# A three-layer decoder on one core: biases of q, k and v taken out of TensorE's sums, three steps of the pipeline moved

## The chip, the cores and the metric

The kernel runs on one core of a Trainium2 chip. Its engines are TensorE (PE in the profile, with its weight loads as PEld), VectorE (DVE), ScalarE (ACT), GpSimd (POOL) and the queue of the transfers, SyncE (SP). The metric is the time on the device in microseconds (us), the median of several executions; less is better.

## What is computed

The input x has 64 blocks of 128 tokens with 512 numbers each, in float32. Three layers run one after the other, each followed by a layer norm over the 512 numbers of a token (`x = _layernorm(x + layer(x))`):

```python
# 1 attention between the 16 heads (of 32 numbers each) of one token
q, k, v = (rope(x @ Wq.T + bq), rope(x @ Wk.T + bk), x @ Wv.T + bv)   # rope: of q and k
att = softmax(einsum('bshd,bstd->bsht', q, k) / sqrt(32), axis=-1)
layer = swapaxes(einsum('bsht,bstd->bshd', att, v), 1, 2).reshape(B, S, E) @ Wo.T + bo
# 2 mLSTM over a block, with k = v = ctx; log_D from the gates (of [q, k, v]), by cumulative sums
C = (q @ k.T / sqrt(32)) * exp(log_D - max_log_D);  h = C @ v / normalizer;  layer = head norm of h * ln_scale
# 3 eight experts, of which each token takes the one with the highest gate
gate = sigmoid(slope * (score - center));  sel = argmax(gate)
layer = (1 - gate_sel) * x + gate_sel * (bias_sel + degen_sel @ (update_sel @ (x - debias_sel)))
```

In layer 1 the heads of one token meet only each other, and q and k of a token are turned by the same angles, which cancels in the scores, so the kernel leaves the turning out. It takes two tokens at a time, in blocks of 32 by 32 with a mask. The biases bq, bk and bv are added before anything else is done with the products.

## The kernel before

A tile is one block of 128 tokens; there are 64. The kernel is a software pipeline written out by hand: `step(a)` of every engine issues the parts of seven tiles at once, of the newest one `a` and of the older ones `b` to `g` (one to six tiles back). Each engine runs its own `step` in its own order and meets the others only in semaphores. Ten steps are written out, then a loop runs 26 times over two steps each, and the last steps are written out again. In the program every semaphore counts tiles, so `upto(t, n)` means "done for the tile n before t".

The parts that the change touches, by the engine's order within a step:

- **PE.** `p_xT` (transposes of x), `m_gate`, `a_S` (the 128 small products of the scores, L440, after four products of a mask, L434), `m_HT`, `p_q`, `m_H`, `m_cT`, `m_aT`, `x_Y`, `a_O` (128 small products, L454), `p_v`, `x_x2T`, `a_proj`, `p_k`, `m_QK`, `m_x1T` (transposes of x1), `x_F` (experts' product), `x_LT`. A `product` is eight products with the high parts of the operands (L386, L387) and four with a low part (L389), each 128 by 128 by 512. Ahead of those of q, k and v stands `bias` (L382), one bfloat16 product of ones with three rows that hold the bias in parts. `a_S` waits for all four `m_C` of DVE.
- **PSUM.** q and the experts' product share bank 4; bank 5 takes most transposes; k, the transposes of x2, LT and Y share bank 6; v and the gates bank 7.
- **DVE.** In order: `m_gsum`, `a_max`, `a_sub`, `m_scan` (M), `a_sum`, `a_rec`, `r_stats`, `p_QT`, `a_PT`, `x_choose`, `r_norm`, `x_y3`, `r_var`, `r_x2`, `a_low`, `x_stats`, then `x_gate`, which ends with L1087 (g_key), L1095 and L1097 (L); `a_r1` (r1, L990, waits for the projection), `a_stats`, `a_x1` (x1, L1001), `p_KT` (L929), four `m_C` (L1024), `x_shift`, `p_low`.
- **ACT.** Copies out of PSUM, exponentials and roots; `p_xT` (x_high, L617) opens its step, `m_x1T` (L649) closes it. `m_Dx` follows the landing of M, which SP writes to memory and reads back spread over the partitions.
- **POOL.** `r_r2` of tile d (L852: r2 + x1) opens its step, then three masks `m_mask` (L825, tiles of Dx), `p_xres` (L816: the residual + bo), `a_scale` (L820), `x_score`, `r_nn`, `m_c1`, the fourth mask, `r_y` (L840) and `r_y2` (L847) of tile c, and `x_nm` (L875). A POOL step begins in time when DVE and ACT are about two thirds through theirs.
- **SP.** `store_v` writes v to memory, and `load_VG` reads it back in the order that `a_O` wants; the queue is in order.

Before the first step, SP loads the biases, 2 KB each, into one partition, DVE splits them in three bfloat16 parts (`w_split`), and PE runs 68 products of ones to keep busy.

Of the kernel before, what the change touches and what calls it, by code (L numbers as in the profile page):

```python
# [27 lines left out]
P = 128  # L28
# [28 lines left out]
WARM = 68  # L57
# [47 lines left out]
def bass_decoder(nc, x, ctx, wq, wk, wv, wo, bqkv, bo, rope, ident, mask_l, mask_r, head_rows,  # L105
                 w_gate, b_gate, ln_scale, w_expert, debias, degen, expert_rows, out):
    with ExitStack() as stack:
# [8 lines left out]
        bias3 = sb("bias3", [P, 3 * E], BF16)  # L116
        bias_mid = sb("bias_mid", [1, 3 * E], BF16)
# [111 lines left out]
        once = """first_in const_in lowo_set bias_step prod_set shift_ps scale_set  # L229
            shift_set pads_set high_set low_set center_set mean_set""".split()  # L230
        each = """xT_ps xhigh_sb xlow_sb q_ps k_ps v_ps QT_sb KT_sb v_sb xres_sb
# [9 lines left out]
        four = "Dx_sb Dm_sb C_sb w_in".split()  # L241
# [10 lines left out]
        bias_in = [t[0:1, :] for t in (y3[0], y3[1], yo)]  # L252
        bias_rest = [t[0:1, :] for t in (x1[0], x1[1], x2[0])]

        firsts = [(id_sb[:], ident), *[(bias_in[n], bqkv[:, n * E:(n + 1) * E]) for n in range(3)]]
# [7 lines left out]
        FIRST_IN = 16 * len(firsts)  # L263
# [33 lines left out]
        def _(sp):  # L297
# [24 lines left out]
            def store_v(t):  # L322
                sp.wait_ge(s.v_sb, upto(t))
                sp.dma_start(v_dram[t.parity()], v_sb[:]).then_inc(s.v_out, 16)
# [12 lines left out]
            for dst, src in firsts:  # L337
                sp.dma_start(dst, src).then_inc(s.first_in, 16)
            for n in (0, 2, 1):
                load_weight(n)  # L340
            load_x(Tile(1))
# [31 lines left out]
        def _(pe):  # L373
# [7 lines left out]
            def bias(b, n):  # L381
                mm(bank[b][:], ones_bf[:], bias3[:, n * E:(n + 1) * E], start=True, stop=False)  # L382

            def product(b, high, low, n, first):
                for c in range(CH):
                    mm(bank[b][:], high[:, c, :], w_high[n][:, c, :], start=first and c == 0, stop=False)  # L386
                    mm(bank[b][:], high[:, c, :], w_low[n][:, c, :], start=False, stop=False)  # L387
                for c in range(CH):
                    last = mm(bank[b][:], low[:, c, :], w_high[n][:, c, :], start=False, stop=c == CH - 1)  # L389
                return last  # L390
# [8 lines left out]
            def p_q(t):  # L399
                if begins(t, 0):  # L400
                    pe.wait_ge(s.low_set, 1)
                    pe.wait_ge(s.bias_step, 5)
                pe.wait_ge(s.xlow_sb, upto(t))
                edge(pe, t, (s.xhigh_sb, 0), (s.QT_sb, 1), (s.fn1_sb, 5))
                bias(4, 0)
                product(4, x_high, x_low, 0, False).then_inc(s.q_ps, 1)

            def p_k(t):
                if begins(t, 0):
                    pe.wait_ge(s.low_set, 3)  # L410
                    pe.wait_ge(s.bias_step, 15)
                if begins(t, 3):
                    pe.wait_ge(s.shift_set, 1)
                pe.wait_ge(s.x2T_sb, upto(t, 4))
                edge(pe, t, (s.xhigh_sb, 0), (s.xlow_sb, 0), (s.Hs_sb, 3), (s.y3_sb, 6), (s.LT_sb, 6))
                bias(6, 1)
                product(6, x_high, x_low, 1, False).then_inc(s.k_ps, 1)

            def p_v(t):
                if begins(t, 0):  # L420
                    pe.wait_ge(s.low_set, 2)
                    pe.wait_ge(s.bias_step, 10)
# [108 lines left out]
            def x_F(t):  # L531
                pe.wait_ge(s.x2T_sb, upto(t))
                pe.wait_ge(s.QT_sb, upto(t, -4))
                edge(pe, t, (s.KT_sb, -4))
                for c in range(CH):
                    last = mm(bank[4][:, 0:NW], x2T[:, c, :], wx_sb[:, c, :], start=(c == 0), stop=(c == CH - 1))  # L536
                last.then_inc(s.F_ps, 1)

            def x_LT(t):
                pe.wait_ge(s.L_sb, upto(t))  # L540
                pe.wait_ge(s.KT_sb, upto(t, -5))
                edge(pe, t, (s.Hs_sb, -2), (s.y3_sb, 1), (s.x2T_sb, -1))
# [7 lines left out]
            def x_constants():  # L550
                pe.wait_ge(s.prod_set, 3)
                pe.wait_ge(s.KT_sb, 3)
# [5 lines left out]
            for _ in range(WARM):  # L558
                mm(bank[5][:, 0:P], ones_bf[:], ones_bf[:], start=True, stop=True)
            pe.wait_ge(s.center_set, 12)  # L560
            pe.wait_ge(s.first_in, FIRST_IN)

            def step(a):
# [11 lines left out]
                if b.real():  # L575
                    a_S(b)
                if d.real():
# [27 lines left out]
                if f.real():  # L605
# [703 lines left out]
```

## Time and profile before

| | |
|---|---|
| runs | 1588.48, 1593.91, 1596.02 us; median 1593.91 |
| profiled execution | 1595.41 us, of which the span from the first to the last instruction is 1593.7 |
| busy | PE 1518.9 us (95%), PEld 1199.6 (75%), DVE 1323.9 (83%), ACT 946.1 (59%), POOL 697.1 (44%) |
| chain that ended last | PE 92%, DVE 3%, issue 3%, ACT 1%, DMA 1% |
| DMA | 174.71 MB, mean 110 GB/s |

The profile shows one execution. Each instruction has a start and a duration; matmuls overlap, and their ends are modelled, so the distance from start to start tells more of PE than the durations. DVE and ACT overlap neighbours by up to a tenth of a microsecond as well. A line can be that of a helper that several parts call, so the names of the tiles written and read tell which part it is.

### The profile page before, as it was taken

How to read it: one execution, taken by the hardware profiler on the slowest of the kernel's cores; microseconds unless marked ns; L12 is line 12 of the kernel's file. 1: busy time of each engine (PE TensorE's matmuls, PEld its weight loads, DVE VectorE, ACT ScalarE, POOL GpSimd, SP SyncE). 2: the span in 40 equal slices, each digit the busy share in tenths (PEclk: the TensorE clock that was granted, in tenths of full speed). 3: DMA queues.
4: the chain of work that ended last, by engine and by line, in shares of the span. 5: the costliest groups of instructions: out<-in, count | busy, mean ns of one | idle time of the engine just before them, and what ended most of it. 6: DMA issues, size and time to landing. Idle time of an engine off the chain costs nothing.

```text
span 1593.7 us, 67946 instructions
## 1 busy us (share of the span) xinstructions
PE 1518.9 (95%) x27404; PEld 1199.6 (75%) x27404; DVE 1323.9 (83%) x3273; ACT 946.1 (59%) x2897; POOL 697.1 (44%) x1039
## 2 busy tenths in 40 slices
PE   6889999999999999999999999999999999999974
PEld 4667777777777777777777777777777778777752
DVE  6466888788888888888888888888888888888865
ACT  3354656556656665665666566566656656665652
POOL 2133435445534544543454454445445534544541
PEclk8999999999999999999999999999999999999965
DMA  6233333333333433433343333334333333433310
GB/s 205 82 98 86 115 115 108 103 110 119 115 110 106 132 102 107 122 113 111 106 130 103 106 123 113 112 106 132 103 113 114 118 108 105 132 103 118 90 62 33
DMA packets 195143, 174.71 MB, mean 110 GB/s; under 512 B 141887, under 2 KB 143551, under 8 KB 186890
## 3 DMA queue, kind: packets, MB, share of 16 engines
q1 hardware_dynamic: 195082, 173.87, 36.1%
q8 instruction: 42, 0.69, 0.2%
q14 instruction: 19, 0.16, 0.0%
HBM read 139.76 MB, written 34.08 MB: 109 GB/s over the span
## 4 chain that ended last, share of the span: by engine, by line
PE 92%; DVE 3%; issue 3%; ACT 1%; DMA 1%; SPq 0%; POOL 0%; DVEq 0%; POOLq 0%; ACTq 0%
PE bank L386 15%; PE bank L387 15%; PE bank L389 15%; PE bank L378 8%; PE quad L440 5%; PE quad L454 5%; PE bank L513 4%; PE bank L548 4%; PE quad L501 4%; PE bank L483 4%; PE bank L536 4%; PE quad L523 4%; PE bank L382 4%; PE quad L434 1%; PE bank L494 1%
## 5 line engine op out<-in xcount | busy, mean ns | idle before, releaser
L820 POOL TENSOR_TENSOR ex<-ex,w_rec 128x512 f32<-128x512 f32 x64 | 67.2, 1050 | 585.2 <-DVE w_rec L964 585.2
L679 ACT ACTIVATE Dx<-Mb,a_col 128x128 f32<-128x128 f32 x1024 | 319.5, 391 | 2.6 <-DMA Mb<-m_rows 2.4
L825 POOL TENSOR_SCALAR_AFFINE_SELECT Dx<-Dx 128x512 f32<-128x512 f32 x256 | 157.2, 637 | 71.2 <-ACT Dx L679 71.2
L1024 DVE SCALAR_TENSOR_TENSOR Dx<-quad,Dx 128x512 f32<-128x512 f32 x256 | 158.1, 677 | 5.4 <-POOL Dx L825 3.1
L721 ACT ACTIVATE ln<-ve 128x1 f32<-128x1 f32 x192 | 38.3, 199 | 202.8 <-DVE ve L985 202.8
L649 ACT ACTIVATE x1T<-bank 128x512 f32<-128x512 f32 x64 | 38.3, 599 | 151.2 <-PE bank L378 151.2
L386 PE MATMUL bank<-wv_high,x_high 128*128 128x512 f32 x256 | 115.4, 451 | 1.8 <-issue 1.8
L386 PE MATMUL bank<-wq_high,x_high 128*128 128x512 f32 x256 | 115.8, 452 | 0.0
L454 PEld LDWEIGHTS quad<-PT,VG 32*32 32x32 f32 x8192 | 74.9, 103 | 52.0 <-issue 51.3
L386 PE MATMUL bank<-wk_high,x_high 128*128 128x512 f32 x256 | 113.9, 445 | 0.0
L386 PE MATMUL bank<-wo_high,O_high 128*128 128x512 f32 x256 | 106.1, 414 | 0.0
L387 PE MATMUL bank<-wv_low,x_high 128*128 128x512 f32 x256 | 103.8, 406 | 0.0
L387 PE MATMUL bank<-wq_low,x_high 128*128 128x512 f32 x256 | 103.5, 404 | 0.0
L387 PE MATMUL bank<-wk_low,x_high 128*128 128x512 f32 x256 | 101.7, 397 | 0.0
L387 PE MATMUL bank<-wo_low,O_high 128*128 128x512 f32 x256 | 100.1, 391 | 0.0
L1001 DVE TENSOR_SCALAR x<-r,mv,rs 128x512 f32<-128x512 f32 x64 | 66.0, 1032 | 32.5 <-ACT rs L724 32.5
L378 PE MATMUL bank<-id_sb,x 128*128 128x128 f32 x512 | 82.4, 284 | 10.7 <-DVE x2sq L1056 7.4
L990 DVE TENSOR_TENSOR r<-bank,xr 128x512 f32<-128x512 f32 x64 | 44.3, 692 | 53.8 <-PE bank L389 53.8
L513 PE MATMUL bank<-Dx,c 128*32 128x128 f32 x2048 | 74.0, 284 | 15.1 <-issue 6.3
L454 PE MATMUL quad<-PT,VG 32*32 32x32 f32 x8192 | 82.7, 200 | 5.6 <-issue 4.3
L816 POOL TENSOR_TENSOR xr<-xr,bo_sb 128x512 f32<-128x512 f32 x64 | 87.3, 1364 | 0.1
L980 DVE BATCH_NORM_STATS2 st<-r 128x6 f32<-128x512 f32 x128 | 85.3, 667 | 2.2
(164 smaller groups left out, 4350.8 us busy)
## 6 DMA issues: line engine op xcount, KB each, us to landing
Mb<-m_rows SPq DMA_DIRECT2D x64, 1024.0 KB, 4.7
xb<-in_x SPq DMA_DIRECT2D x256, 64.0 KB
cb<-in_ctx SPq DMA_DIRECT2D x64, 256.0 KB, 2.7
xr<-in_x SPq DMA_DIRECT2D x64, 256.0 KB, 2.9
v_rows<-v_sb SPq DMA_DIRECT2D x64, 256.0 KB, 2.7
VG<-v_rows SPq DMA_DIRECT2D x64, 256.0 KB, 3.9
out_dram<-yo SPq DMA_DIRECT2D x64, 256.0 KB, 2.8
Dx<-in_wq SPq DMA_DIRECT2D x4, 256.0 KB, 3.6
```

The source lines that it names most:

```text
L378: last = nc.tensor.transpose(dst[:, c * P:(c + 1) * P], src[:, c * P:(c + 1) * P], id_sb[:])
L386: mm(bank[b][:], high[:, c, :], w_high[n][:, c, :], start=first and c == 0, stop=False)
L387: mm(bank[b][:], high[:, c, :], w_low[n][:, c, :], start=False, stop=False)
L389: last = mm(bank[b][:], low[:, c, :], w_high[n][:, c, :], start=False, stop=c == CH - 1)
L440: last = mm(quad[32 * c:32 * c + 32, w, 32 * v:32 * v + 32], QT[rows, cols], KT[rows, cols], start=False, stop=True, skip_group_check=True ...
L454: last = mm(quad[32 * w:32 * w + 32, c, 32 * v:32 * v + 32], VG[rows, w, v, :], PT[rows, w, v, :], start=True, stop=True, skip_group_check ...
L513: last = mm(bank[7][32 * j:32 * j + 32, n * P:(n + 1) * P], c1[t.parity()][:, 4 * n + j, :], Dx[t.parity()][:, j, n, :], start=True, stop= ...
L679: last = go(Dx[t.parity()][:, j, n, :], Mb[t.parity()][:, h, :], ACT.Exp, bias=a_col[t.parity()][:, h:h + 1], scale=-1.0)
L816: tt(xr[t.parity()][:], xr[t.parity()][:], bo_sb[:], ALU.add).then_inc(s.xres_sb, 1)
L825: nc.gpsimd.affine_select(Dx[t.parity()][:, j], Dx[t.parity()][:, j], compare_op=ALU.is_ge, fill=0.0, base=0, pattern=[[0, CH], [1, P]], c ...
L980: nc.vector.bn_stats(st[:], r[:]).then_inc(st_sem, 1)
L1024: stt(out=Dx[t.parity()][:, j], in0=quad[:, j, :].rearrange("p (c n) -> p c n", n=P), scalar=float(D) ** -0.5, in1=Dx[t.parity()][:, j], o ...
```

## The change

- **q and k.** The biases are loaded as full 128 by 512 tiles (`bias_bc`). ACT copies bq (scaled) and later bk into bank 4 (`p_seed_q`, `p_seed_k`), and the products of q and k, both in bank 4 now, add to what lies there. The two `bias` products are gone. `p_seed_q` is the first part of ACT's step and waits for KT of the tile before; `p_seed_k` stands after `r_sq` and waits for QT of its own tile.
- **v.** Its `bias` product is gone too. POOL adds bv in place, `p_vb`, as the first part of its step; `store_v` waits for that.
- **Experts.** `x_F` and `x_shift` use bank 6. `x_LT` moves on PE from the end of a step to behind `a_S` of the next, and on ACT to behind `a_exp`.
- **POOL.** `r_r2` moves up to directly behind `r_y2` of the same tile. `p_xres` waits for KT of its tile.
- **Start.** The splitting of the biases is gone, and PE runs 117 products of ones, into bank 4.

```diff
-            def bias(b, n):
-                mm(bank[b][:], ones_bf[:], bias3[:, n * E:(n + 1) * E], start=True, stop=False)
 ...
             def p_q(t):
                 pe.wait_ge(s.xlow_sb, upto(t))
-                edge(pe, t, (s.xhigh_sb, 0), (s.QT_sb, 1), (s.fn1_sb, 5))
-                bias(4, 0)
+                pe.wait_ge(s.seedq_sb, upto(t))
+                edge(pe, t, (s.xhigh_sb, 0))
                 product(4, x_high, x_low, 0, False).then_inc(s.q_ps, 1)
 ...
             def p_k(t):
-                pe.wait_ge(s.x2T_sb, upto(t, 4))
-                bias(6, 1)
-                product(6, x_high, x_low, 1, False).then_inc(s.k_ps, 1)
+                pe.wait_ge(s.seedk_sb, upto(t))
+                product(4, x_high, x_low, 1, False).then_inc(s.k_ps, 1)
 ...
             def p_v(t):
-                bias(7, 2)
-                product(7, x_high, x_low, 2, False).then_inc(s.v_ps, 1)
+                product(7, x_high, x_low, 2, True).then_inc(s.v_ps, 1)
 ...
         # PE, step
                 if b.real():
                     a_S(b)
+                if g.real():
+                    x_LT(g)
 ...
                 if e.real():
                     x_F(e)
-                if f.real():
-                    x_LT(f)
 ...
         # ACT
+            def p_seed_q(t):
+                act.wait_ge(s.KT_sb, upto(t, 1))
+                go(bank[4][:], bias_bc[0][:], ACT.Copy, scale=float(D) ** -0.5).then_inc(s.seedq_sb, 1)
+            def p_seed_k(t):
+                act.wait_ge(s.QT_sb, upto(t))
+                go(bank[4][:], bias_bc[1][:], ACT.Copy).then_inc(s.seedk_sb, 1)
 ...
         # POOL
             def p_xres(t):
+                pool.wait_ge(s.KT_sb, upto(t))
 ...
+            def p_vb(t):
+                pool.wait_ge(s.v_sb, upto(t))
+                pool.wait_ge(s.acol_sb, upto(t, 2))
+                tt(v_sb[:], v_sb[:], bias_bc[2][:], ALU.add).then_inc(s.vb_sb, 1)
 ...
             def step(a):
-                if d.real():
-                    r_r2(d)
+                if a.real():
+                    p_vb(a)
 ...
                     r_y(c)
                     r_y2(c)
+                    r_r2(c)
                 if f.real():
                     x_nm(f)
```

## Rows read from the trace of the kernel before

**Rows 1.** Busy time in one stretch: PE, PEld, DVE, ACT, POOL, then clock, DMA.

```profile
1000.00:1200.00 200.00, 198.81 (x3775) 157.90 (x3773) 175.39 (x435) 126.21 (x390) 91.10 (x137) 1.00 0.37 112
```

**Rows 2.** Timeline of PE (start, us, engine, line, out<-in, count), step that ends at 815.85.

```profile
801.68 0.39 PE L382 MATMUL bank<-bias,ones_bf 128*128 128x512 bf16 x1
...
802.14 0.40 PE L387 MATMUL bank<-wv_low,x_high 128*128 128x512 f32 x1
...
805.07 0.48 PE L386 MATMUL bank<-wo_high,O_high 128*128 128x512 f32 x1
805.39 0.39 PE L387 MATMUL bank<-wo_low,O_high 128*128 128x512 f32 x1
...
815.85 1.29 PE L440 MATMUL quad<-KT,QT 32*32 32x32 f32 x128
```

**Rows 3.** The same view: the scores of the step before and of the step after.

```profile
792.31 1.29 PE L440 MATMUL quad<-KT,QT 32*32 32x32 f32 x128
...
838.84 1.29 PE L440 MATMUL quad<-KT,QT 32*32 32x32 f32 x128
```

**Rows 4.** Timeline of DVE in that step; in brackets idle time before and what ended it.

```profile
806.99 0.29 DVE L1095 TENSOR_SCALAR L<-g_key,g_kmax,g_max 128x8 f32<-128x8 f32 x1
...
808.11 0.69 DVE L990 TENSOR_TENSOR r<-bank,xr 128x512 f32<-128x512 f32 x1 [0.57 <-PE bank L389]
...
810.51 1.63 DVE L1001 TENSOR_SCALAR x<-r,mv,rs 128x512 f32<-128x512 f32 x1 [0.51 <-ACT rs L724]
812.07 1.06 DVE L929 STREAM_TRANSPOSE KT<-bank 128x512 f32<-128x512 f32 x1
812.98 2.45 DVE L1024 SCALAR_TENSOR_TENSOR Dx<-quad,Dx 128x512 f32<-128x512 f32 x4
```

**Rows 5.** Timeline of POOL in the same step.

```profile
805.44 1.29 POOL L847 TENSOR_TENSOR r<-r,lns_sb 128x512 f32<-128x512 f32 x1
807.26 0.34 POOL L875 TENSOR_SCALAR nm<-mv,rs 128x1 f32<-128x1 f32 x1 [0.52 <-ACT rs L724]
807.56 1.30 POOL L852 TENSOR_TENSOR r<-r,x 128x512 f32<-128x512 f32 x1
808.80 1.82 POOL L825 TENSOR_SCALAR_AFFINE_SELECT Dx<-Dx 128x512 f32<-128x512 f32 x3
810.58 1.28 POOL L816 TENSOR_TENSOR xr<-xr,bo_sb 128x512 f32<-128x512 f32 x1
```

**Rows 6.** Timeline of an earlier step: x1 and the POOL instruction that starts after it.

```profile
271.30 0.55 DVE L1001 TENSOR_SCALAR x<-r,mv,rs 128x512 f32<-128x512 f32 x1 [0.51 <-ACT rs L724]
271.45 1.53 POOL L816 TENSOR_TENSOR xr<-xr,bo_sb 128x512 f32<-128x512 f32 x1
```

**Rows 7.** Timelines of DVE and POOL around the first tile's L.

```profile
146.94 1.15 DVE L1095 TENSOR_SCALAR L<-g_key,g_kmax,g_max 128x8 f32<-128x8 f32 x1
148.12 0.23 DVE L1097 TENSOR_TENSOR L<-fz,L 128x64 f32<-128x64 f32 x1
...
146.76 1.29 POOL L847 TENSOR_TENSOR r<-r,lns_sb 128x512 f32<-128x512 f32 x1
148.13 1.36 POOL L852 TENSOR_TENSOR r<-r,x 128x512 f32<-128x512 f32 x1
```

**Rows 8.** Timeline of ACT: instructions behind the places of the two new copies.

```profile
801.25 0.21 ACT L706 ACTIVATE f_e<-f_v 128x8 f32<-128x8 f32 x1 [0.59 <-POOL f_v L869]
...
814.54 0.60 ACT L617 ACTIVATE x_high<-bank 128x512 fp32r<-128x512 f32 x1 [1.05 <-PE bank L378]
```

**Rows 9.** Timelines of SP, POOL and PE: the first tile's v on its way to O.

```profile
29.72 0.45 SPq L324 DMA_DIRECT2D v_rows<-v_sb  x1
...
33.90 0.38 SPq L330 DMA_DIRECT2D VG<-v_rows  x1
...
35.69 1.27 POOL L816 TENSOR_TENSOR xr<-xr,bo_sb 128x512 f32<-128x512 f32 x1
...
41.34 1.28 PE L454 MATMUL quad<-PT,VG 32*32 32x32 f32 x128 [1.64 <-issue]
```

More of the change, by code:

```diff
@@ L56 @@
 PEEL = 10
-WARM = 68
+WARM = 117
 class Tile:
@@ L115, in bass_decoder @@
         w_low = [sb(f"w{n}_low", [P, CH, E], F32R) for n in "qkvo"]
-        bias3 = sb("bias3", [P, 3 * E], BF16)
-        bias_mid = sb("bias_mid", [1, 3 * E], BF16)
+        bias_bc = [sb(f"bias_{n}", [P, E]) for n in "qkv"]
         ones_bf = sb("ones_bf", [P, P], BF16)
@@ L240, in bass_decoder @@
             ve3_sb ln3_sb rs3_sb nm3_sb yo_sb""".split()
-        four = "Dx_sb Dm_sb C_sb w_in".split()
+        four = "Dx_sb Dm_sb C_sb w_in b_in".split()
         two = "x_in c_in r_in mb_in v_in".split()
@@ L336, in _ @@
             load_x(Tile(0))
-            for dst, src in firsts:
-                sp.dma_start(dst, src).then_inc(s.first_in, 16)
+            sp.dma_start(id_sb[:], ident).then_inc(s.first_in, 16)
             for n in (0, 2, 1):
                 load_weight(n)
+                sp.dma_start(bias_bc[n][:], bqkv[:, n * E:(n + 1) * E].broadcast_to([P, E])).then_inc(s.b_in[n], 16)
             load_x(Tile(1))
@@ L379, in transposes @@
                 return last
-            def bias(b, n):
-                mm(bank[b][:], ones_bf[:], bias3[:, n * E:(n + 1) * E], start=True, stop=False)
             def product(b, high, low, n, first):
                 for c in range(CH):
-                    mm(bank[b][:], high[:, c, :], w_high[n][:, c, :], start=first and c == 0, stop=False)
-                    mm(bank[b][:], high[:, c, :], w_low[n][:, c, :], start=False, stop=False)
+                    mm(bank[b][:], high[:, c, :], w_high[n][:, c, :], start=first and c == 0, stop=False, skip_group_check=True)
+                    mm(bank[b][:], high[:, c, :], w_low[n][:, c, :], start=False, stop=False, skip_group_check=True)
                 for c in range(CH):
-                    last = mm(bank[b][:], low[:, c, :], w_high[n][:, c, :], start=False, stop=c == CH - 1)
+                    last = mm(bank[b][:], low[:, c, :], w_high[n][:, c, :], start=False, stop=c == CH - 1,
+                              skip_group_check=True)
                 return last
@@ L532, in x_F @@
                 pe.wait_ge(s.x2T_sb, upto(t))
-                pe.wait_ge(s.QT_sb, upto(t, -4))
-                edge(pe, t, (s.KT_sb, -4))
                 for c in range(CH):
-                    last = mm(bank[4][:, 0:NW], x2T[:, c, :], wx_sb[:, c, :], start=(c == 0), stop=(c == CH - 1))
+                    last = mm(bank[6][:, 0:NW], x2T[:, c, :], wx_sb[:, c, :], start=(c == 0), stop=(c == CH - 1))
                 last.then_inc(s.F_ps, 1)
@@ L557, in _ @@
             pe.wait_ge(s.center_set, 2)
-            for _ in range(WARM):
-                mm(bank[5][:, 0:P], ones_bf[:], ones_bf[:], start=True, stop=True)
+            for n in range(WARM):
+                last = mm(bank[4][:, n % 4 * P:(n % 4 + 1) * P], ones_bf[:], ones_bf[:], start=(n == 0), stop=True,
+                          skip_group_check=True)
+            last.then_inc(s.warm_ps, 1)
             pe.wait_ge(s.center_set, 12)
-            pe.wait_ge(s.first_in, FIRST_IN)
+            pe.wait_ge(s.first_in, 16)
             def step(a):
@@ L755, in step @@
                 if a.real():
+                    p_seed_q(a)
                     p_xT(a)
@@ L768, in step @@
                     a_exp(b)
+                if g.real():
+                    x_LT(g)
                 if e.real():
@@ L938, in p_KT @@
                 edge(dve, t, (s.S_ps, 1))
-                turn(KT, 6, "p (g n h)").then_inc(s.KT_sb, 1)
+                turn(KT, 4, "p (g n h)").then_inc(s.KT_sb, 1)
             def p_low(t):
```

56 lines of the change are left out of this document (22 added, 34 removed).

## The prediction

> **What bounds the kernel now.** I read the busy time by stretches first. In the middle of the run PE is busy for 198.81 of 200 us at the full clock, 2.4 GHz [rows 1], and DVE for 175 of the 200. The chain that ended last says the same of the whole run, 92% PE (the table of the profile). So an instruction taken from PE is worth its time as long as nothing else becomes late, and DVE, at 88%, is the first to ask about. The second view is the time from the scores of one step to those of the next: 815.85 - 792.31 = 23.54 us, and then 22.99 [rows 2, 3], 46.53 for the two steps of the loop's body. Two steps with the same work differ by 0.55, so something besides PE decides the longer one. The third view, the timeline of DVE, shows what. x1 takes 1.63 us in the long step [rows 4], and 0.55 in another [rows 6]. In the long one POOL's addition to the residual starts 0.07 after x1 and ends at 811.86 [rows 5], and x1 ends 0.28 later, at 812.14. In the other, POOL's instruction starts 0.15 after x1 and is itself the longer one, 1.53 instead of 1.28 [rows 5, 6]. So the two engines exclude each other here: x1 is first if the other starts at least 0.15 after it, and last if 0.07. Behind x1 stand KT and the four C, to 815.43, and the scores start 0.42 after that [rows 2, 4]. This is a second chain, almost as long as PE's.
>
> **The change on PE.** A bias product and the first two starts behind it: from 801.68 to 802.14, 0.46 for two products, 0.23 each [rows 2]. The product of the projection has no bias; from its first start to its second 0.32 pass, as its weights aren't loaded ahead [rows 2]. So without a bias, v and q, which stand behind small products as this one stands behind transposes, win between 0.46 - 0.32 = 0.14 and 0.23 each, and k, which stands behind large products, 0.23. I take 0.14 for q and v, since the projection is the nearest row: 0.14 + 0.14 + 0.23 = 0.51 a step, at most 0.69. LT only moves, from ahead of the next x to behind the scores; it is one product of 128 columns, so it costs less than the 0.23 of one with 512, and it is taken away in one place and added in the other. PE's own step would be 46.53 / 2 - 0.51 = 22.75, or less, as the long step also holds a wait for C.
>
> **On ACT** two copies of 128 by 512 are new. The nearest row, a copy out of PSUM, is 0.60 [rows 8]; I know no row of one into PSUM and allow 0.5 to 0.8. The copy for k falls into the 0.59 ahead of f_e, the one for q into the 1.05 ahead of x_high, in which ACT waits for PE [rows 8]. KT, for which the second waits, ends at 813.13 and x_high starts at 814.54 [rows 4, 8], so it fits; I cost both at nothing. Without that cover the copy for k would push O_high, and by it the projection, by up to 0.8 a step.
>
> **On POOL** vb is a 128 by 512 addition, 1.28 [rows 5], ahead of three masks, which take 1.82 together [rows 5]. POOL has room. The residual's addition goes behind KT, so it no longer meets x1. But now two other things meet. First, r2 goes directly behind r_y2. L (L1095) starts 0.26 after r_y2's end: 806.99 against 806.73 [rows 4, 5]. r2 starts 0.08 after the end of the instruction that it waits for (148.13 against 148.05, [rows 7]), so L will be issued with r2 running. What that does is in the trace: for the first tile L was issued 0.18 after r_y2 had started, and took 1.15 instead of 0.29, to 148.09, just behind r_y2's end at 148.05 [rows 4, 7]. So L ends with r2: r2 runs from 806.81 to 808.10, L1095 to 808.13, L1097 0.03 later for 0.23, to 808.39 [rows 5, 7]. The addition r1 stands behind L on DVE. It started at 808.11, released by the projection [rows 4]; now it starts at about 808.31 (DVE's instructions may start 0.07 ahead of the end of the one before, as KT does, [rows 4]), while the projection is earlier by the 0.28 of q and v. From there x1 follows in 2.40, as before (810.51 - 808.11, [rows 4]): at 810.71.
>
> The Trainium skill, page "SBUF — State Buffer", section "Who interferes with whom", gives the rule for it: DVE and GpSimd share a port pair as an exclusive lock, held for a whole instruction, and not the shape but who issues first decides who waits. The trace agrees in the 1.15 of L and the 1.63 of x1.
>
> Second, x1 now meets the masks. POOL after r2: nm for 0.34, vb for 1.28, three masks [rows 5]. From the end of one to the start of the next it is between -0.04 (807.60 to 807.56, [rows 5]) and +0.08 [rows 7]. With -0.04 everywhere: nm 808.06 to 808.40, vb 808.36 to 809.64, masks from 809.60; the third starts 1.82 - 0.64 = 1.18 later, at 810.78, and ends at 811.42. It starts 0.07 after x1: x1 loses, and ends at 811.70. With +0.08 at the boundary of the loop's body, where branches stand and which one of two steps has, the third mask starts at 810.90, 0.19 after x1: x1 wins, behind the second mask, which ends at 810.95, and ends at 811.23.
>
> **The sum of a step**, from the scores at 792.31. C ends 3.29 after x1's end and the scores start 0.42 later [rows 2, 4]. Where x1 loses: 811.70 + 3.71 = 815.41, so 23.10. Where it wins: 814.94, so 22.63, below PE's 22.75. To both I add 0.05 for LT behind the scores, which pushes O and O_high less q's share (0 to 0.23 of it, less 0.14; the chain from M to POOL may hide it all): 23.15 and 22.8. If each happens in one of two steps, the mean is 22.98 against 23.27: 0.29 x 52 steps of the loop = 15 us. The written-out steps in front and behind have the same parts with fewer neighbours; I allow 2 us there.
>
> **The start.** Biases spread over all partitions come behind each weight on SP's queue, and x_high waits for the first of them; the splitting goes, so k of the first tile comes some us earlier. But vb of the first tile stands behind POOL's preparations, where now the first residual starts, 35.69; it ends at 36.97, so v is stored 7.2 later than at 29.72 [rows 9]. It was read back from 33.90 on, which would be 41.1, and O started at 41.34 [rows 9]. So the first O is late by 0 to 7.2; with the landing still to come I take 3. The 49 further products of ones fall into time in which PE waits for weights. Behind a later store_v on SP stand loads for later tiles, with a step to spare.
>
> **The total:** 1593.7 - 15 - 2 + 3 = 1580 of span. The profiled execution has 1.7 around its span and is 1.5 above the median of the runs, which cancels: **1580**.
>
> **Rivals.** (1) x1 loses in both steps: 23.15, 0.12 x 52 = 6, less 3 for the start and more 1 in the other steps: 1590. For it: the margin at 0.07 is known to lose, and no row lies between it and 0.15. If ACT's copies or LT cost up to 0.25 a step more, it comes to 1603. (2) x1 wins in both, or L isn't held: PE's 22.75 is the bound, (23.27 - 22.75) x 52 = 27, and 1 more net elsewhere: 1568; with 0.23 for each bias it would be 9 less. For it: PE's bound now. Against it: L's 1.15. (3) Slower: L is held twice. L1097 has two operands in SBUF; if vb has started when it asks, it waits for vb as well, until 809.64. Then r1 starts at 809.8 instead of 808.31, x1 at 812.2, with no mask left; it ends at 812.75, and the scores start at 816.46, a step of 24.15 and 24.2 with the 0.05: 0.93 x 52 = 48, 1643. It decides on whether vb starts before L1097, at 808.16; by the sum above nm stands between them, and vb starts at 808.36. Against it: with r2 starting 0.01 after it, L1097 still took 0.23 [rows 7]. By the same section of the skill's page on SBUF, two SBUF inputs of DVE do contend with a POOL instruction that reads SBUF; the trace's 0.23 shows only the case in which DVE was first.
>
> **How the numbers follow.** Mixed as forecast 0.40 (1572 to 1588 with the bounds), rival 1 0.33 (1586 to 1606), rival 2 0.16 (1558 to 1574), rival 3 0.11. A measurement of this kernel can tell about 0.5%, 8 us, from no change. Faster by more, below 1586: 0.37 + 0.16 + 0.03 = 0.56; slower by more, above 1602: 0.11 + 0.08 = 0.19; the rest 0.25. The range 1563 to 1606 leaves out rival 3 and the low end of rival 2.
>
> **What would show it.** L1095 at about 1.15 in nearly all steps, not 0.29, and r1 no longer released by the projection; x1 between 0.5 and 1.1 and never beside the residual; the scores 22.8 and 23.15 apart in turn; f_e and x_high starting on time behind the copies; the first O near 44. The forecast is wrong if L stays at 0.29, if L1097 grows beyond 0.3, or if O_high starts late behind the copy for k.

## The result, and the profile after

The changed kernel takes 1594.8 us (median of 20 runs, 1589.9 to 1604.3) against 1591.5 of the kernel before (20 runs beside them): ratio 1.0024, 95% interval 1.0013 to 1.0035. The interval lies above 1, so by these runs the change costs some 3 us; by the bound of 0.5% that the prediction set for a measurement of this kernel that is no change, where 1580, faster by 14, had been forecast. The profiled execution has a span of 1595.1 us.

Of the page after, the first row gives the busy time of the engines, the second the chain of work that ended last:

```profile
PE 1492.2 (94%) x27261; PEld 1191.4 (75%) x27261; DVE 1342.5 (84%) x3256; ACT 1006.1 (63%) x3025; POOL 769.5 (48%) x1103
...
DVE 49%; PE 30%; issue 14%; ACT 3%; POOL 3%; DMA 1%; DVEq 1%; SPq 0%; POOLq 0%; ACTq 0%
```

PE lost 27 us of work, and the chain, 92% PE before, is now half DVE: the work was taken from PE, and DVE became late. One step of the loop shows where. First PE, from the scores of one step to those of the next (start, duration, in brackets the idle time and what ended it):

```profile
819.71 1.29 PE L426 MATMUL quad<-KT,QT 32*32 32x32 f32 x128
...
842.63 0.24 PE L420 MATMUL quad<-pair_r,pair_l 32*128 32x128 bf16 x4 [0.40 <-DVE Dx L1034]
842.80 1.29 PE L426 MATMUL quad<-KT,QT 32*32 32x32 f32 x128
```

Then DVE in that step, the lines that answer to [rows 4]:

```profile
834.43 1.14 DVE L1105 TENSOR_SCALAR L<-g_key,g_kmax,g_max 128x8 f32<-128x8 f32 x1
835.61 0.26 DVE L1107 TENSOR_TENSOR L<-fz,L 128x64 f32<-128x64 f32 x1
835.79 0.68 DVE L1000 TENSOR_TENSOR r<-bank,xr 128x512 f32<-128x512 f32 x1
...
838.17 0.91 DVE L1011 TENSOR_SCALAR x<-r,mv,rs 128x512 f32<-128x512 f32 x1 [0.51 <-ACT rs L722]
839.01 1.05 DVE L939 STREAM_TRANSPOSE KT<-bank 128x512 f32<-128x512 f32 x1
839.92 2.46 DVE L1034 SCALAR_TENSOR_TENSOR Dx<-quad,Dx 128x512 f32<-128x512 f32 x4
```

And POOL beside it, which answers to [rows 5]:

```profile
832.89 1.29 POOL L856 TENSOR_TENSOR r<-r,lns_sb 128x512 f32<-128x512 f32 x1
834.26 1.29 POOL L861 TENSOR_TENSOR r<-r,x 128x512 f32<-128x512 f32 x1
835.53 0.26 POOL L884 TENSOR_SCALAR nm<-mv,rs 128x1 f32<-128x1 f32 x1
835.75 1.29 POOL L844 TENSOR_TENSOR v_sb<-v_sb,bias_v 128x512 f32<-128x512 f32 x1
837.00 1.81 POOL L827 TENSOR_SCALAR_AFFINE_SELECT Dx<-Dx 128x512 f32<-128x512 f32 x3
840.29 1.27 POOL L818 TENSOR_TENSOR xr<-xr,bo_sb 128x512 f32<-128x512 f32 x1 [1.49 <-DVE KT L939]
```

L asks while r2 runs and ends with it; x1 starts with the third mask, which ends at 838.81, and ends 0.27 after it, at 839.08. In the loop this holds in every step, not in every second one (minimum, median and maximum in ns of x1, from 400 to 1500 us):

```profile
L1011 DVE TENSOR_SCALAR x<-r,mv,rs x48: 899/912/922, 399.3 to 1485.4; 128x512 f32<-128x512 f32 x48
```

So the step is 23.11 us, where it was 23.27 on the mean of the two in [rows 2, 3] and 23.22 over the whole loop before, in which a few of the long steps are only 23.07. From the scores of tile 13 to those of tile 62 the changed kernel gains 5.6 us on the kernel before. But the scores of tile 13 come 7.1 us later in it, 357.7 against 350.6, and that is the second half of the result: in these two profiles the steps in front of the loop, with its first turn, lose what the loop gains.

### The profile page after: what moved, and what is told of

Its sections match the earlier page's. It is cut to its first block, busy times and chain, and to the rows that moved or that the text cites. A ratio compares the mean times of both kernels' runs of the same rounds, so it can differ in the third digit from the quotient of the medians.

```text
span 1595.1 us, 67800 instructions
## 1 busy us (share of the span) xinstructions
PE 1492.2 (94%) x27261; PEld 1191.4 (75%) x27261; DVE 1342.5 (84%) x3256; ACT 1006.1 (63%) x3025; POOL 769.5 (48%) x1103
## 4 chain that ended last, share of the span: by engine, by line
DVE 49%; PE 30%; issue 14%; ACT 3%; POOL 3%; DMA 1%; DVEq 1%; SPq 0%; POOLq 0%; ACTq 0%
DVE Dx L1034 7%; DVE st L990 6%; PE quad L426 5%; PE bank L378 5%; DVE L L1105 4%; PE bank L379 4%; PE bank L381 4%; DVE g_key L1097 3%; DVE h_ve L1052 3%; PE bank L532 3%; PE bank L499 3%; DVE r L1000 2%; DVE O_low L984 2%; PE quad L509 2%; PE bank L373 2%
## 5 line engine op out<-in xcount | busy, mean ns | idle before, releaser
L818 POOL TENSOR_TENSOR xr<-xr,bo_sb 128x512 f32<-128x512 f32 x64 | 81.6, 1275 | 94.2 <-DVE KT L939 94.2
L378 PE MATMUL bank<-wq_high,x_high 128*128 128x512 f32 x256 | 110.0, 430 | 10.2 <-DVE wq_low L1163 9.4
L378 PE MATMUL bank<-wv_high,x_high 128*128 128x512 f32 x256 | 111.6, 436 | 2.1 <-issue 1.5
L378 PE MATMUL bank<-wk_high,x_high 128*128 128x512 f32 x256 | 101.9, 398 | 0.0
L844 POOL TENSOR_TENSOR v_sb<-v_sb,bias_v 128x512 f32<-128x512 f32 x64 | 82.9, 1295 | 12.9 <-ACT v_sb L621 12.6
L426 PE MATMUL quad<-KT,QT 32*32 32x32 f32 x8192 | 82.9, 200 | 4.1 <-issue 4.1
L856 POOL TENSOR_TENSOR r<-r,lns_sb 128x512 f32<-128x512 f32 x64 | 82.7, 1292 | 5.0
```

The lines of the kernel that those rows point to most:

```text
L426: last = mm(quad[32 * c:32 * c + 32, w, 32 * v:32 * v + 32], QT[rows, cols], KT[rows, cols], start=False, stop=True, skip_group_check=True ...
L818: tt(xr[t.parity()][:], xr[t.parity()][:], bo_sb[:], ALU.add).then_inc(s.xres_sb, 1)
L844: tt(v_sb[:], v_sb[:], bias_bc[2][:], ALU.add).then_inc(s.vb_sb, 1)
L856: tt(r2[:], r2[:], lns_sb[:], ALU.mult).then_inc(s.y2_sb, 1)
```

## Experiments: what sets the step of the loop

Each is the changed kernel with the edit shown, unless it says otherwise.

**nm ahead of r2.** The first POOL instruction behind r_y2 is then not one that DVE's L can meet.

```diff
                     r_y2(c)
-                    r_r2(c)
                 if f.real():
                     x_nm(f)
+                if c.real():
+                    r_r2(c)
```

> The changed kernel with one swap on POOL: nm of the finished tile ahead of the sum r2. In the changed kernel r2 begins at 13.2 us after the scores' end, L begins at 13.4 and takes 1.14 instead of 0.29, and r1 begins 0.43 after the projection's end. With nm first, r2 runs from about 14.0 to 15.3, vb to 16.6, the three masks to 18.4. Theory (DVE's operations from SBUF to SBUF wait for the POOL operation under way, and that sets the step): L takes 0.29, r1 starts at the projection's end (about 14.4), x1 asks at about 16.8 while the first mask runs (16.6 to 17.2). If x1 waits for that mask alone it ends at 17.4 to 17.7, 0.35 to 0.65 earlier than now: PE's own work then sets the step, 22.75 instead of 23.1, and the time is 12 to 18 us below the changed kernel's. If x1 waits for all three masks it ends at 18.6, 0.6 later than now: 23.6 a step, and 25 to 30 us more. Rival (the step is set by something else, as the transfers of v or PE's order): L gets shorter and the time stays within 3 us.

1574.1 us, ratio to the kernel before 0.9875 (0.9851 to 0.9899). DVE and POOL in one step:

```profile
851.30 0.29 DVE L1106 TENSOR_SCALAR L<-g_key,g_kmax,g_max 128x8 f32<-128x8 f32 x1
...
852.28 0.69 DVE L1001 TENSOR_TENSOR r<-bank,xr 128x512 f32<-128x512 f32 x1 [0.43 <-PE bank L381]
854.68 0.60 DVE L1012 TENSOR_SCALAR x<-r,mv,rs 128x512 f32<-128x512 f32 x1 [0.51 <-ACT rs L722]
...
854.36 2.00 POOL L827 TENSOR_SCALAR_AFFINE_SELECT Dx<-Dx 128x512 f32<-128x512 f32 x3
```

L is back at 0.29, and r1 is released by the projection again. x1 starts during the first mask and goes in between it and the second: the three masks take 2.00 instead of 1.81. Over the loop x1 takes 0.55 to 0.86, 0.65 in the median. The step is 22.60 (mean of tiles 13 to 61), and PE is busy in 599.34 of the 600 us from 600 to 1200, with no wait in the profile. The theory holds, in its first branch, and PE's bound is lower than I had put it.

**The third mask behind x1.** A useless sum of 128 by 8 carries the wait.

```diff
                     m_mask(c, 1)
+                    after_x1(b)      # waits for x1 of tile b, then tt(idle, ...) of 128x8
                     m_mask(c, 3)
```

> The changed kernel, but the third mask waits until x1 of the following tile is done, with a useless sum of 128x8 on POOL ahead of it (about 0.2 us) that carries the wait. L stays held (1.14). Theory (x1 is late because the third mask starts with it, and each step of the loop pays that): x1 takes 0.55 to 0.6 instead of 0.91, ends 0.3 earlier in every step, the fourth product C follows 0.3 earlier, and the step goes from 23.1 to PE's 22.75 to 22.8: 15 to 18 us below the changed kernel's time, though POOL has more to do. Rival (the step is set elsewhere): x1 gets shorter and the time stays within 3 us. Third possibility: the third mask, now up to 18.6, delays the fourth C product, and the time grows.

1576.1 us, 0.9894 (0.9875 to 0.9913). More work on POOL, and 18.7 us less. x1 takes 0.546 in the median, L still 1.14, and the step is 22.73.

**v's bias on 16 columns** (the rest of v's bias is left out).

```diff
-                tt(v_sb[:], v_sb[:], bias_bc[2][:], ALU.add).then_inc(s.vb_sb, 1)
+                tt(v_sb[:, 0:16], v_sb[:, 0:16], bias_bc[2][:, 0:16], ALU.add).then_inc(s.vb_sb, 1)
```

> The changed kernel, but v's bias is added to 16 of its 512 columns alone (the rest of v's bias is left out): POOL's sum vb shrinks from 1.29 to about 0.2 us and the three masks run 1.1 us earlier, from about 14.95 to 16.8 after the scores' end, clear of x1 at 17.15. L stays held. Theory: x1 takes 0.55 to 0.6 in both steps, the step is PE's 22.75 to 22.8, and the time is 15 to 18 us below the changed kernel's: the place of vb on POOL, 0.3 us a step through x1, is what ate the gain. Rival (step set elsewhere): within 3 us. If the start's loss comes from the late first addition of v's bias and not from PE's code, the lead of the scores at tile 13 does not move, since the first addition is late by its wait and not by its length.

1575.0 us, 0.9899 (0.9875 to 0.9923); the step is 22.74. Two ways of parting x1 from the third mask, one with more and one with less work, give the same step: the meeting was the cost. The first experiment, in which L isn't held either, comes 0.13 lower; what makes this 0.13 was not parted.

**nm ahead of r2, and all three masks behind x1.**

```diff
+                    after_x1(b)
                     m_mask(c, 0)
                     m_mask(c, 1)
                     m_mask(c, 3)
```

> The changed kernel with nm ahead of r2 and all three masks behind x1 (a useless sum of 128x8 on POOL carries the wait). Neither L nor x1 has a POOL operation beside it. Theory: L 0.29, r1 at the projection's end, x1 0.55 to 0.6 from about 16.85 in every step, C ends at 20.7 instead of 21.3 after the scores' end, PE waits for nothing, and the step is PE's sum alone, 22.6 to 22.75: 18 to 25 us below the changed kernel's time, and the lowest of the four. Rival (step set elsewhere): within 3 us. A cost that could show: with the masks from 17.5 to 19.4 the first and second C products come first in line behind them.

1601.8 us, 1.0059 (1.0037 to 1.0081): the opposite of what I expected. DVE and POOL in one step:

```profile
860.97 0.55 DVE L1018 TENSOR_SCALAR x<-r,mv,rs 128x512 f32<-128x512 f32 x1 [0.51 <-ACT rs L723]
861.43 1.07 DVE L946 STREAM_TRANSPOSE KT<-bank 128x512 f32<-128x512 f32 x1
863.07 2.48 DVE L1041 SCALAR_TENSOR_TENSOR Dx<-quad,Dx 128x512 f32<-128x512 f32 x4 [0.57 <-POOL Dx L832]
...
861.75 1.81 POOL L832 TENSOR_SCALAR_AFFINE_SELECT Dx<-Dx 128x512 f32<-128x512 f32 x3
```

x1 is free, but C, which takes the quarters in the order 1, 3, 0, 2, waits 0.57 for the second mask in each step, and the step is 23.1 again. A conflict was traded for a wait of the same size; the masks fit between r2 and C only if they run ahead of x1 or around it.

**The kernel before, with the one wait that keeps xres away from x1.**

```diff
             def p_xres(t):
+                pool.wait_ge(s.KT_sb, upto(t))
```

> The kernel before with one wait more: POOL's xres waits for KT, as the change has it, so that it no longer runs beside x1. Then x1 takes 0.55 to 0.6 in both steps of the loop instead of 1.63 and 0.61. Theory (PE's own work sets the step before): the step of PE, 22.6 measured without it in the first experiment and 0.51 more for the three bias products, is 23.1, so it goes from 23.25 to 23.1 at best: 0 to 8 us less, 1584 to 1592. Rival (x1's lateness sets every second step): 22.98 in both steps, 14 us less, 1578, as much as the whole change was to bring.

1578.7 us, 0.9932 (0.9910 to 0.9954): the rival. x1 takes 0.551 in the median instead of 1.63 in every second step, and the step is 23.02. Busy time from 600 to 1200 us, columns as in [rows 1]:

```profile
600.00:1200.00 600.00, 598.02 (x11116) 477.31 (x11109) 520.18 (x1304) 379.18 (x1172) 279.01 (x416) 1.00 0.38 114
```

The profile gives PE no wait in this stretch, so 23.02, and not the mean of 23.27 between two scores, was PE's own step before. With PE full at 22.60 in the first experiment, the change took 0.42 from it. That is not the price of the bias products alone. PE in the kernel before, from where v starts ([rows 2], 801.68) and from k's bias product, each to the next part:

```profile
804.72 0.60 PE L378 MATMUL bank<-id_sb,x 128*128 128x128 f32 x4
...
807.91 0.39 PE L382 MATMUL bank<-bias,ones_bf 128*128 128x512 bf16 x1
...
811.04 1.17 PE L501 MATMUL quad<-x1T,cT 32*128 32x128 f32 x32
```

The same without bias products, in the first experiment:

```profile
823.37 0.50 PE L378 MATMUL bank<-wv_high,x_high 128*128 128x512 f32 x1
...
826.28 0.60 PE L373 MATMUL bank<-id_sb,x 128*128 128x128 f32 x4
...
829.46 0.40 PE L378 MATMUL bank<-wk_high,x_high 128*128 128x512 f32 x1
...
832.35 1.17 PE L487 MATMUL quad<-x1T,cT 32*128 32x128 f32 x32
```

v goes from 3.04 to 2.91 and k from 3.13 to 2.89; by the medians of the loop q gives 0.13, v 0.12 and k 0.24, in sum 0.49. LT in its new place takes some 0.08 of that back: on the mean of the loop it is 1.53 instead of 1.36 from the scores to the products of C and c, and 1.48 instead of 1.57 from x_F to the gates.

## Experiments: what the steps in front of the loop lose

Counting PE's instructions in the order of their starts (weight loads and waits among them), the stops of PE that no wait explains stand at the same numbers in every kernel: 193 plus a multiple of 256. This is one of them, PE of the changed kernel, at instruction 5057 within O:

```profile
164.38 1.20 PE L440 MATMUL quad<-PT,VG 32*32 32x32 f32 x119
168.50 0.34 PE L440 MATMUL quad<-PT,VG 32*32 32x32 f32 x9 [2.92 <-issue]
168.77 0.80 PE L378 MATMUL bank<-wv_high,x_high 128*128 128x512 f32 x1
169.36 0.63 PE L379 MATMUL bank<-wv_low,x_high 128*128 128x512 f32 x1
169.79 0.63 PE L378 MATMUL bank<-wv_high,x_high 128*128 128x512 f32 x1
...
175.22 0.40 PE L378 MATMUL bank<-wo_high,O_high 128*128 128x512 f32 x1
175.45 0.40 PE L379 MATMUL bank<-wo_low,O_high 128*128 128x512 f32 x1
```

119 of the 128 small products run, PE stops for 2.92 us, and after it the products start 0.43 us apart until 172, not 0.23 as from 175 on. The granted clock of this stretch, 150 to 180 us, is 0.89: the stop costs a second time, since the clock is at its lower level, 1.2 GHz, for some us behind it. The page of the changed kernel has 42 transfers, 0.69 MB, in the queue of instructions, so 16 KB each (packets, MB, share of the DMA engines):

```profile
q8 instruction: 42, 0.69, 0.2%
```

They fall on the steps in front of the loop, on its first turn (from 258 to 310 us) and on the steps behind it; in the later turns there are none. So PE's instructions come in pieces of 256, and a stop follows where a cut falls into quick work. That a stop is the wait for a piece, the transfers show: in all 18 traces each of these stops between 36 and 350 us ends 2.2 to 3.0 us after a transfer of 16 KB has started in that queue. The Trainium skill, page "Runtime: NRT & Kernel Launch", section "Instruction fetch mechanics", has the pieces, 16 KB of 256 instructions, and calls a crossing mostly hidden; the traces agree in the 256, and show stops of 0.6 to 3.7 us at seven to ten of the crossings between 36 and 350 us.

**101 warm-up products instead of 117, and 61.** Both move all later cuts.

```diff
-WARM = 117
+WARM = 101      # and 61
```

> The changed kernel with 101 warm-up products instead of 117, which takes 32 instructions out ahead of everything else on PE. In the traces of the kernel before and of the changed kernel the stops of PE in the first twelve steps that no wait explains stand at the same instruction numbers of PE in both, 193 plus a multiple of 256, and they come where the 240 instructions before such a number were worked off in under about 2.2 us (scores, O, the products of C and c). Theory A (PE's instructions come in pieces of 256, and the step they cut decides): the stops move by 32 instructions in the code and stay at 193 plus multiples of 256; worked out from the changed kernel's instruction times, six stops are left instead of eight between 36 and 303 us, 10 us instead of 13. The scores' lead on the kernel before at tile 13, now +7.1 us, falls by 3 us or more as the clock falls less often, and the loop stays at 23.1 a step; the time is 2 to 6 us below the changed kernel's. Theory B (the loss of the first steps comes from the late first O, whose transfer of v waits for POOL): nothing moves but by noise, tile 13 stays at +5 to +9.

1595.0 us, 1.0014 (0.9998 to 1.0029). The cuts stayed at 193 plus multiples of 256, as theory A has it, but I had forecast the stops badly: ten with 15.5 us, against eight with 15.8 in the changed kernel. The 2.2 us do not hold either: ahead of three of the sixteen stops in the traces of the two kernels the 240 instructions took 4.2 to 6.3 us. Tile 13 stayed at +6.9, and the time did not move. Neither theory was helped.

> The changed kernel with 61 warm-up products instead of 117 (112 instructions fewer ahead of the steps). Theory A (stops at every 256th instruction where it falls into quick work): worked out from the changed kernel's times, ten stops instead of eight between 36 and 303 us, 19 us instead of 13; the scores at tile 13 come 4 to 10 us later than in the changed kernel (+11 to +17 against the kernel before), and the time is 4 to 10 us above the changed kernel's. Theory B (late first O): tile 13 stays at +5 to +9 and the time is that of the changed kernel. The stops of each run tell by their instruction numbers.

1811.3 us, 1.1391 (1.1362 to 1.1419), a step of 24 to 28.5 us in the loop, 26.7 on the mean. No theory had this. The transfers from 600 to 900 us by queue (packets, MB, share of the engines), first of the changed kernel, then of this one:

```profile
q1 hardware_dynamic: 38480, 34.19, 37.0%
```

```profile
q1 hardware_dynamic: 33082, 29.87, 33.0%
q8 instruction: 49, 0.80, 1.1%
```

The loop fetched its own instructions again in every turn. That gave theory C: the loop's body, 1732 instructions, stays in place if it touches no more than seven pieces.

**85 products**, to test it.

> The changed kernel with 85 warm-up products. With 61 of them the time was 1811 us and 49 pieces of PE's instructions were fetched between 600 and 900 us, with 101 and 117 it was 1595 us and none was. Theory C (the pieces are cut at PE's instruction 193 plus multiples of 256, and the loop's body of about 1732 instructions stays in place only where it touches no more than 7 pieces): counted from the first scores product of the loop, 52 instructions behind the body's start, the body starts 35 instructions behind a cut with 117 products and ends 25 ahead of the eighth piece, 3 behind a cut with 101, and with 85 it would start 29 ahead of a cut, so it touches 8 pieces: fetches in every turn of the loop, steps of 25 to 27.5 us and 1750 to 1830 us, though only 16 products are taken out. Rival D (fewer warm-up products do harm by degrees, through the clock at the start or the distance from 117): 1595 to 1660 us, no fetch in the loop.

1895.2 us (two runs), 1.192 (1.186 to 1.198), and 48 pieces fetched from 600 to 900 us. 117 and 101 products do no harm, 85 and 61 cost 300 and 216 us: not by degrees but by the place of the body. By the count, the kernels here whose body ends ahead of the eighth piece, be it by 1 or 2 instructions, keep it, and the two whose body touches that piece fetch. The size of the loss I had put too low by 65 us: the step is 28.7 on the mean. Not all of it is the fetching itself, for the granted clock from 600 to 900 us is 0.87 with 85 products and 0.94 with 61, where it is 1.00 in the changed kernel.

**The first vb early.** Called ahead of the loop over wo's low part, and left out of the first step.

```diff
+            p_vb(Tile(0))
             pool.wait_ge(s.high_set, 4)
             for c in range(CH):
                 last = tt(w_low[3][:, c, :], w_in[3][c], w_high[3][:, c, :], ALU.subtract)
```

> The changed kernel, with the first tile's sum vb on POOL ahead of the low part of wo and the gate's weights instead of behind them. v of the first tile is on ACT's side at 28.9 us, POOL is idle until 31.1, so the sum ends at about 30.3 instead of 38.7, v's transfers end by about 38.5, and the first O starts when PT is there, at 40 to 41.5 instead of 44.5. Theory B (the first steps' loss of 7 us is the late first O): the scores' lead at tile 13 falls from +7 to +2 to +4, and the time by 3 to 5 us. Theory A (stops of PE's instructions and the clock after them): in the changed kernel the late first O was made up by tile 3 (-3.7), so tile 13 stays within 2 us of +7 or moves either way with the clock, and the time within 2 us.

1595.1 us, 1.0019 (1.0000 to 1.0037). The first O starts at 42.86 instead of 44.53, later than I expected, and the time is that of the changed kernel. In the one profile the scores of tile 13 come 3.4 us earlier, but the two traces still agree at tile 5 (156.40 and 156.21) and part behind it, after the stop at 165.7 that both have, 2.37 us here and 2.92 there. So the late first O is made up by tile 5; stops at 58 and 82 us, 2.4 in sum, that only the kernel with the early vb has there, take a part in that.

**Eight written-out steps instead of ten**, in four kernels.

```diff
-PEEL = 10
+PEEL = 8
```

With nm ahead of r2:

> The first experiment's kernel (nm ahead of r2) with eight written-out steps ahead of the loop instead of ten. In the loop no piece of PE's instructions is fetched, and its step is 22.6; the written-out steps 8 to 11 take 24.6 on the mean of the kernel with nm ahead of r2 (with 28.2 in the step in which the loop begins, 10 to 11). Theory A (the written-out steps pay for PE's instructions): two written-out steps less save 2 to 6 us, and the long step of 28.2 moves from tile 10 to tile 8: 1568 to 1572. Theory B (they are long for their work or their waits, not for being written out): no change, 1573 to 1575.

1564.6 us, 0.9833 (0.9809 to 0.9857): 9.6 less than with ten, more than expected.

The kernel before:

> The kernel before with eight written-out steps instead of ten. In the changed kernel with nm ahead of r2 the same edit took 9.6 us off. Theory A (written-out steps pay for the fetching of PE's instructions, whatever the change): the kernel before gains as well, 5 to 10 us, to 1582 to 1587. By theory C its body (1745 instructions) would start 45 behind a cut and end 2 ahead of the eighth piece, so no fetches in the loop; if the count is off by more than 2, the loop fetches and the time is over 1750. Rival (the changed kernel's written-out steps alone are slow): within 3 us of 1592.

1590.1 us, 1.0001 (0.9987 to 1.0016): no change, the rival.

The changed kernel:

> The changed kernel with eight written-out steps instead of ten, and nothing else. Theory A (PE's stops at the cuts of its instruction pieces, and the low clock after them, make the changed kernel's first steps long): the cuts 9153 and 9409 and the loop's first turn move, 4 to 5 us of stops go, and the time falls by 6 to 10 us, to 1585 to 1589, the loop's step staying at 23.1. Theory E (eight steps helped the first experiment's kernel because its loop is quicker than its written-out steps, 22.6 against 24.6): here the loop's step is 23.1, so two steps less save at most 2 x 0.5 plus noise, 1592 to 1595.

1593.5 us, 1.0010 (0.9987 to 1.0032): theory E.

The kernel before with the wait of xres:

> The kernel before with xres behind KT (1578.7 us) and eight written-out steps. Theory A: the stops behind 156 us are 5.2 us, of which the cuts 9153 and 9409 hold 3.1, and the kernel before with eight steps got a new one of 1.75 at 7617: 1 to 2 us less, 1576 to 1578. Theory E (fewer written-out steps help where the loop is quicker than these): 23.0 in the loop against 24.0 in the written-out steps here, so 2 to 4 us less, 1574 to 1576.

1578.9 us, 0.9905 (0.9883 to 0.9927): no change against ten steps.

So fewer written-out steps pay only for the kernel whose loop is much quicker than they are (22.6 against 24.6). That is worth 4 of its 9.6 us; for the rest the two profiles show stops of 13.4 instead of 16.2 us and a clock of 0.96 instead of 0.93 from 40 to 350 us, which was not parted. In the changed kernel the stops at 9153 and 9409 are gone with eight steps, one of 0.87 at 7617 is new, and the 6 us or more that theory A had for it did not come.

**The quickest: nm ahead of r2, eight steps, the first vb early.**

> The fastest kernel so far (nm ahead of r2, eight written-out steps; 1564.6 us) with the first tile's sum vb ahead of the low part of wo on POOL. If the late first O is a lasting part of the start's cost (theory B), 2 to 4 us less, 1561 to 1563. If it is made up within the first five steps, as in the changed kernel's trace, within 1.5 us of 1564.6.

1561.1 us (five runs), 0.9803 (0.9786 to 0.9821), 2% below the kernel before, the best of all. It is 3.5 below the same kernel with the late vb, whose interval overlaps this one, so it does not tell whether the late first O lasts in this kernel.

**The two kernels once more**, for the scatter of their starts.

> The changed kernel, unchanged, for a second profile: how far the first twelve steps scatter from run to run. If the lead of the scores at tile 13 on the profile of the kernel before is again +5 to +9 us, the loss of the start belongs to the kernel; if it lies below +3, it belongs to the execution. The stops of PE should stand at the same instruction numbers, the clock after them may differ.

1586.2 us (one run). Tile 13 at 348.0, where the first profile had 357.7.

> The kernel before, unchanged, for a second profile of its start. By the medians its scores of tile 13 lie at 347 us from the start on the mean; the changed kernel's two profiles had 358 and 348. If the start's cost belongs to the change, this one lies at 343 to 351; if starts scatter alike for both kernels, it may lie at 355 or later.

1591.9 us (one run). Tile 13 at 349.7, where the first profile had 350.6.

The start depends on the execution, then, by up to 10 us in the changed kernel. What goes with it is the clock. Busy time from 40 to 350 us, the last columns the granted clock, the share of DMA and GB/s; first the changed kernel's two profiles:

```profile
40.00:350.00 310.00, 280.41 (x5132) 225.35 (x5133) 226.48 (x534) 177.34 (x531) 135.33 (x183) 0.94 0.35 103
```

```profile
40.00:350.00 310.00, 283.30 (x5358) 228.05 (x5362) 235.00 (x550) 182.71 (x545) 140.52 (x189) 0.97 0.36 107
```

The same with nm ahead of r2, and for the kernel before with the wait of xres:

```profile
40.00:350.00 310.00, 280.34 (x5109) 225.04 (x5110) 217.43 (x521) 172.63 (x514) 133.06 (x180) 0.93 0.35 102
```

```profile
40.00:350.00 310.00, 292.08 (x5425) 233.22 (x5426) 232.33 (x558) 172.16 (x523) 123.05 (x176) 0.98 0.35 104
```

| kernel | scores of tile 13, us | clock, 40 to 350 us | stops at cuts behind 36 us | of these, behind 156 us |
|---|---|---|---|---|
| nm ahead of r2 | 362.1 | 0.93 | 16.2 us | 11.2 us |
| changed | 357.7 | 0.94 | 15.8 | 10.6 |
| changed, again | 348.0 | 0.97 | 11.7 | 9.2 |
| before | 350.6 | 0.97 | 11.8 | 4.8 |
| before, again | 349.7 | 0.99 | 12.5 | 5.5 |
| before, xres behind KT | 344.5 | 0.98 | 11.7 | 5.2 |

Behind 156 us, where the first profiles of the two kernels still agree (tile 5 at 156.2 and 156.7), the changed kernel's stops are some 4 to 6 us longer in sum, since its cuts fall into O and between O and v's product. But that alone does not make the loss. In its second profile the changed kernel has these longer stops and loses nothing: all its stops together are no longer than those of the kernel before, the clock is no lower, tile 13 is 2 us earlier, and its 1586.2 us lie below all 20 runs beside the first result. So the loss is not fixed in the code, though by the medians it is what mostly happens. In the table the start is long where the stops in sum are long and the clock is low; with nm ahead of r2 and all masks behind x1 it is long (357.1) with stops of 14.3 us and the clock at 0.97. How much of the loss either makes by itself was not parted: the edits that moved the cuts did not shorten the stops. That stays open.

## Why the prediction was wrong

- **L, r1, the masks' order: right.** L was held in every step (1.14 for 1.15 forecast), L1107 was not (0.26), and r1 followed it instead of the projection. Rival 3, L held twice, was excluded for the reason given: nm stood between.
- **x1 and the third mask: the step that failed.** I let x1 lose in one step of the body and win in the other, by a gap of 0.08 at the loop's boundary taken from a row of the first tile [rows 7]. In the changed kernel POOL's instructions from r2 to the masks overlap by 0.02 to 0.04 in both steps, and nm, which no longer waits for ACT, took 0.26, not 0.34. So the third mask starts with x1 in both: rival 1, whose step of 23.15 came as 23.11 and whose gain of 6 us in the loop came as 5.6, where I had forecast 15. (I took the loop for 26 turns and 52 steps; on PE it runs 27 and 54. That would change the 15 by 0.6.)
- **PE's bound: mis-sized; the price of the bias products: right.** Half of a long and a short step is not PE's step when the long one holds a wait: PE's own step was 23.02, not 23.27. I wrote "or less" and went on with 22.75; it is 22.60, from 23.02 less 0.42. The three bias products are worth 0.49, for 0.51 forecast, and LT, which I had put at nothing on PE, costs some 0.08 there. Rival 2, PE's bound in every step, stood at 27 us; nm ahead of r2, which reaches that bound in the loop, gives 17.7 in all, the start's loss with it.
- **ACT and the residual: right.** The copies hide, as the rows of ACT in the step shown above say: k's ends where f_e starts, and q's ends ahead of x_high, which waits for PE.

```profile
827.95 0.60 ACT L615 ACTIVATE bank<-bias_k 128x512 f32<-128x512 f32 x1
828.57 0.21 ACT L704 ACTIVATE f_e<-f_v 128x8 f32<-128x8 f32 x1
...
840.34 0.60 ACT L609 ACTIVATE bank<-bias_q 128x512 f32<-128x512 f32 x1
841.26 0.60 ACT L602 ACTIVATE x_high<-bank 128x512 fp32r<-128x512 f32 x1 [0.32 <-PE bank L373]
```

- **The start: right in its place, wrong in the sum.** The first O started at 44.53 where I had said near 44, but that was made up by tile 5. For the steps outside the loop I had +3 - 2; it was a loss of some 9: the medians differ by +3.3 with 5.6 gained in the loop. PE's stops in the first 330 us, of which the trace of the kernel before has eight, 11.8 us, were no term of my sum, nor was the clock behind them, and an edit that takes instructions from PE moves what stands at the cuts. What part of the 9 us they make stays open.
- By the Trainium skill's page "SBUF — State Buffer", section "Who interferes with whom", the one who issues first keeps the shared ports for its whole instruction. The runs agree in the whole instruction: x1 came in behind the one mask under way and ahead of the next, and the price of a meeting was the overlap with one instruction, 0.05 to 1.1 us. Who issues first can't be read from the starts in the profile to a tenth of a microsecond: x1 started 0.07 ahead of the residual's addition [rows 4, 5] and waited for it all the same, and in the changed kernel x1 and the third mask start within 0.02 of each other in every step of the loop, and x1 waits in every one.

## What to carry over

Where two engines exclude each other, look for each pair of instructions that comes to lie side by side after an edit, to a tenth of a microsecond, and put an instruction that excludes nothing between; one swapped line or one wait was worth more here (12 and 21 us) than three products taken from the busiest engine while the meeting stood. Before an edit is judged, part the loop from the steps in front of it, by the scores' times in both traces: the one can hide the other. And see in the transfers whether a loop's instructions are fetched in every turn.

## What was not expected of the hardware

The place of PE's instructions decides more than any product: the changed kernel with 16 warm-up products less ran at 1595 us, and with 32 and 56 less, where the loop's body came to touch an eighth piece of 256 instructions, at 1895 and 1811 us. Straight-line code pays stops of up to 3.7 us where quick products reach a cut before the next piece is there, and the granted clock falls at some of them, in the changed kernel's first profile at five of eight; a loop whose body stays in place pays neither from its second turn on. The Trainium skill, page "Runtime: NRT & Kernel Launch", section "Instruction fetch mechanics", gives PE room for 2048 instructions, eight pieces; the runs show that seven stay, and that a taken branch back cost no fetch where they did.
